# Normalizing the probabilities ahead of a quarter's extra piece on VectorE

## The edit

In VectorE's program of the second layer's attention the normalization of a quarter is issued ahead of the quarter's extra piece; before, it was issued behind it. Nothing else is changed.

```diff
                         if r == 2:
                             read_fill((i, 1, 0))
-                        extra(*divmod(i, PAIRS), r)
                         if 0 <= i + 1 < GROUPS:
                             normalize(i + 1, r)
+                        extra(*divmod(i, PAIRS), r)
                         if r != 1:
                             read_fill((i, r, 0))
                         read_fill((i, r, 1))
```

## What the kernel has to compute

```python
q = split_heads(x @ Wq) * DH ** -0.5   # 16 heads
k, v = split(context @ Wkv); k, v = split_heads(k), split_heads(v)
k = concatenate((nk, k), axis=-2)               # null key first
v = concatenate((nv, v), axis=-2)
attn = softmax(einsum('bhid,bhjd->bhij', q, k), axis=-1)
out = einsum('bhij,bhjd->bhid', attn, v)
out = layernorm(out.reshape(b, -1, INNER) @ Wout) * ln_scale + ln_bias
# x = x + tanh(g) * out, then a feed-forward of 8 experts, of which each token takes 2
```

## Baseline

| What | Before |
|---|---|
| Time, median of 3 runs | 1996.27 us |
| Lowest and highest run | 1992.23 and 1998.07 us |
| The profiled execution's own time | 1997.42 us |
| Its span in the profile | 1995.6 us |
| Mean granted TensorE clock | 0.958 |
| TensorE matmul busy | 1801.8 us (90%) |
| VectorE busy | 1223.9 us (61%) |
| ScalarE busy | 1117.5 us (56%) |

### Profiler output for the unedited kernel

One profiled execution on the slowest core, in us unless ns is written; L12 is line 12 of the kernel. 1 busy time (PEld: TensorE's weight loads), 2 busy tenths in 40 slices (PEclk: granted clock), 3 DMA queues, 4 the chain that ended last, 5 costly groups with the idle time before them and its releaser, 6 DMA issues. The chain is left out here.

```text
span 1995.6 us, 28140 instructions
## 1 busy us (share of the span) xinstructions
PE 1801.8 (90%) x9516; PEld 1125.1 (56%) x9516; DVE 1223.9 (61%) x2860; ACT 1117.5 (56%) x2332; POOL 459.1 (23%) x434
## 2 busy tenths in 40 slices
PE   5899998998998489999998999999997889999997
PEld 3455554554554234444544454444444889999997
DVE  4868767776773446444455455644653796666664
ACT  2566666666666135545554555544543566666764
POOL 3010200110110100000000002000011586777775
PEclk9999999999998589999998999999999899999999
DMA  3000000000000490000000000100003649776770
GB/s 95 1 22 1 22 1 1 5 18 1 1 1 1 170 347 2 1 22 1 0 1 22 1 1 18 38 1 0 11 23 120 193 134 269 209 200 191 205 216 6
DMA packets 123054, 128.12 MB, mean 64 GB/s; under 512 B 10912, under 2 KB 118304, under 8 KB 122912
## 3 DMA queue, kind: packets, MB, share of 16 engines
q1 hardware_dynamic: 113584, 117.36, 18.7%
q0 software_dynamic: 8160, 8.67, 2.3%
q10 hardware_dynamic: 1168, 0.30, 0.1%
HBM read 97.43 MB, written 30.69 MB: 64 GB/s over the span
## 5 line engine op out<-in xcount | busy, mean ns | idle before, releaser
L857 DVE TENSOR_REDUCE l_tile_max<-psum 128x1 f32<-128x512 f32 x512 | 342.2, 689 | 108.4 <-PE psum L580 107.0
L718 ACT ACTIVATE l_probs<-psum 128x1024 f32<-128x1024 f32 x256 | 248.4, 1022 | 100.3 <-PE psum L592 96.8
L2320 POOL TENSOR_TENSOR moe_w_lo<-moe_w,moe_w_hi 128x512 fp32r<-128x512 f32 x184 | 258.6, 1413 | 119.3 <-ACT moe_w_hi L2101 117.4
L580 PE MATMUL psum<-l_kT,l_qT 128*128 128x512 f32 x512 | 236.8, 470 | 40.2 <-DVE l_tile_max L857 36.9
L1634 DVE TENSOR_REDUCE l_row_max<-psum 128x2 f32<-128x1024 f32 x128 | 156.5, 1223 | 180.3 <-PE psum L1271 179.4
L1472 ACT ACTIVATE l_null_p<-l_s_null,l_neg_max 128x1 f32<-128x1 f32 x256 | 73.8, 288 | 296.8 <-DVE l_neg_max L1636 296.8
L2031 PE MATMUL psum<-moe_xs_hi,moe_w_hi 128*128 128x256 f32 x736 | 212.2, 288 | 2.1 <-DVE moe_xs_lo L2151 2.1
L2031 PE MATMUL psum<-moe_xs_lo,moe_w_hi 128*128 128x256 f32 x736 | 210.0, 285 | 0.0
L2031 PE MATMUL psum<-moe_xs_hi,moe_w_lo 128*128 128x256 f32 x736 | 210.0, 285 | 0.0
L580 PEld LDWEIGHTS psum<-l_kT,l_qT 128*128 128x128 f32 x512 | 98.3, 193 | 131.0 <-DVE l_tile_max L857 109.7
L1474 ACT ACTIVATE l_probs<-psum,l_neg_max 128x512 f32<-128x512 f32 x256 | 171.5, 670 | 0.0
(11 more groups left out here) (299 smaller groups left out, 3321.5 us busy)
## 6 DMA issues: line engine op xcount, KB each, us to landing
moe_w<-in_moe_w SPq DMA_DIRECT2D x276, 256.0 KB, 4.6
moe_sorted_x<-l_zeros SPq DMA_DIRECT2D x1, 17680.0 KB, 57.0
moe_xs<-moe_sorted_x SPq DMA_DIRECT2D x23, 272.0 KB, 2.8
moe_w<-in_ctxT SPq DMA_DIRECT2D x4, 1024.0 KB, 5.7
moe_w<-in_wkv SPq DMA_DIRECT2D x2, 2048.0 KB, 18.6
x_resid<-in_x SPq DMA_DIRECT2D x4, 512.0 KB, 10.9
l_raw<-in_ctx SPq DMA_DIRECT2D x4, 512.0 KB, 3.6
l_v_raw<-in_ctx SPq DMA_DIRECT2D x4, 512.0 KB, 3.6
```

Of the source, the lines that this page charges most:

```text
L580: nc.tensor.matmul(bank(max_bank(m)), qT[:, q % SLOTS, h, t * P:(t + 1) * P], kT[:, q % SLOTS, h // 2, half * BANK:(half + 1) * BANK], sta ...
L718: nc.scalar.activation(probs[:, n % PT_RING], wide(2 * (n % 2)), ACT.Exp, scale=SCALE).then_inc(exp_done, 1)
L857: nc.vector.reduce_max(tile_max[:, q % 2, t, h, half:half + 1], bank(max_bank(m)), AX_X).then_inc(max_read, 1)
L2320: nc.gpsimd.tensor_tensor(w13_lo[:, k % SPLITS], w13[:, slot_k, :, cols], w13_hi[:, k % SPLITS].bitcast(F32), ALU.subtract).then_inc(w13_s ...
```

## A guess before measuring

The prediction took TensorE to set the second layer's pace. Some 70 us of VectorE work leave the wait, slack before TensorE takes about two thirds, and about 22 us remain on top: 2018 us, between 1998 and 2042.

## On the chip

The kernel now needs 2.7% more time.

| What | Before | After |
|---|---|---|
| Median | 1997.17 us (4 runs, the three from above and one more) | 2047.9 us (4 runs, 2047.51 to 2058.42) |
| The profiled execution's own time | 1997.42 us | 2047.63 us |
| Its span in the profile | 1995.6 us | 2045.8 us |
| Mean granted TensorE clock | 0.958 | 0.954 |

The kernel became slower: the ratio is 1.0269, with a 95% interval of 1.023 to 1.0308. That is about 51 us, and more than the range of the prediction allowed (1998 to 2042 us).

The account below looks back on a forecast made before the run.

Parts of the forecast that it names:

- Direction and mechanism: VectorE: extra pieces leave the wait for exponentials and delay the next maxima; slower by over 0.3%, chance 0.75.
- The amount uncovered: VectorE's wait for exponentials: about 60 quarters with an extra piece, about 1.2 us each, some 70 us leave it.
- the one quarter it argued from: VectorE: normalization first at about 1267.9, statistics after it, next maxima about 1.2 us later than 1269.31.
- The step that failed: Slack before TensorE takes about two thirds of some 70 us, leaving about 22 us.
- the prediction's rival: VectorE's 163.4 us of waiting ahead of the maxima absorb every piece; time stays at 1995 us; within 0.3%, chance 0.18.
- a link that the prediction saw in one quarter: TensorE already waits 2.91 us for ScalarE's copy of the token transposes, which was to follow the later maxima.
- Absorption of lone pieces: Before TensorE: lone extra pieces are absorbed and only runs of two or three quarters pile up; no separate size.
- The clock: TensorE: part of the about 22 us is paid through a lower clock behind longer waits; no size given.

## Review

### Why the prediction failed in its size

- **Direction and mechanism held.** The prediction said that the extra pieces leave VectorE's wait for the exponentials and come to lie ahead of the next quarter's maxima. With only some pieces put behind the normalization (the statistics, which run over three quarters, and the norms and additions that follow them) the kernel took 2034.15 us; with the same pieces one quarter later, but ahead of a normalization, 1985.99 us; the kernel before took 1993.93 us beside them. For these pieces the place against the wait decides, not how late a piece's result comes.
- **The main cause of the slowdown** is therefore the uncovered wait for the exponentials. It grew from 138.7 to 213.8 us, and an uncovered piece holds up the next maxima, the next exponentials and what stands behind them on ScalarE and TensorE.
- **The amount uncovered was right.** The prediction estimated about 70 us from one quarter and some 60 quarters with a piece; the traces show 75.1 us. In the one quarter it argued from, the next maxima came 1.49 us later where about 1.2 us was forecast, and TensorE's wait for the copy behind them rose from 2.91 to 4.57 us.
- **The step that failed** is the one that let slack before TensorE take about two thirds, leaving 22 us, on the ground that lone pieces are absorbed and only runs of pieces pile up. About a third was taken: of 75.1 us uncovered, 50.2 us stand in the span. The pieces put behind the normalization in the run of 2034.15 us cost 40.2 us by themselves, nearly twice what was left for all. Nor was VectorE's waiting for scores, some 180 us, the reserve that the prediction's rival took it for: it fell by 4.3 us only (179.4 to 175.1). Of the 179.4 us, 156.1 us lie at the end of last quarters, ahead of the next group's first maxima, and there the wait moves along with the delay. In one group with three quarters of statistics the last maxima came 3.10 us later in the group, and from them to the next group's maxima 9.90 us passed, as before.
- **One reason the slack was not there** is a link that the prediction saw in one quarter, as TensorE's 2.91 us of waiting, and did not follow further: TensorE's second projection of a last quarter waits for ScalarE's read of the first, which stands behind the quarter's exponentials, and so behind VectorE's maxima. In the group just named TensorE idled 3.06 us there, and the group grew by 3.10 us. With that read ahead of the exponentials the kernel before took 1958.88 us, VectorE's wait for scores in it fell from 179.4 to 110.8 us, and the change still cost 34.8 us (to 1993.65 us) instead of 51 to 54; in twelve groups with two such reads its cost fell from 33.4 to 10.1 us. By which links the rest reaches TensorE was not settled.
- **Absorption of lone pieces** was half right. Of five groups with a single piece four grew by 0.01 us at most and one by 1.56 us. A group with norms of tokens in two quarters grew by 0.55 us, most groups with pieces in three or four quarters by 3 to 6 us, and most groups without any by 0.01 us at most (two beside a run of pieces or of routing changed by +0.84 and -1.60 us).
- **The clock** took a part, as forecast, without a size: TensorE's busy time rose by 12.0 us for the same matmuls while the mean granted clock fell from 0.958 to 0.954; how much of the 12.0 us the clock made was not tried apart. The other 38.2 us of the span are idle time of TensorE.

In the changed kernel VectorE sits idle for 1.28 us ahead of a denominator while 1.41 us of statistics, which ran inside such a wait before, stand behind it. The Trainium skill, "PSUM — Partial Sum Buffer", section "Engine vs sequencer instructions", calls the queues of ScalarE and VectorE strict FIFO, and this trace agrees.

### What to carry to other kernels

On an engine that works in order, put independent work between the instruction that starts another engine's step and the one that waits for its result; its place against that wait counts more than how soon its own result comes. Before counting an engine's idle time as a reserve, follow what a delay of its next result holds up, to the end of the period: a wait that ends with something held up by that result moves along with the delay and pays for nothing. Look for reads that stand behind a long step by program order alone.

### What the runs showed beyond the question

One short read on ScalarE (0.37 us in the group looked at), moved ahead of the last quarter's exponentials in every group that has one, took 35 us off the kernel before (1993.93 to 1958.88 us), though ScalarE was busy for only 56% of the span. By the starts of the maxima its stage got 33.4 us shorter, and 28.2 us of that lie outside the twelve groups named above. In its profiled execution the mean granted clock was 0.969, against 0.958.
